# A power on GpSimd for 256 of the 16384 columns of each half-head

## The chip, the cores and the metric

The kernel runs on one core of one Trainium2 chip. A core has five engines that run side by side, each with its own instruction queue, and that wait for each other through semaphores: TensorE (PE, with its weight loads as PEld), VectorE (DVE), ScalarE (ACT), GpSimd (POOL) and SyncE (SP, which issues DMA transfers). The metric is the device time of one execution in microseconds (us); before the change it is 5151.27 us, the median of 3 runs from 5146.9 to 5152.4.

## What is computed

The reference is one transformer layer on x of 2 x 2048 x 256: attention with 16 heads of width 16, then a mixture of 16 routed and 2 shared experts. The attention does not use a softmax. For each head:

```python
q = _l2norm(to_heads(q)); k = _l2norm(to_heads(k)); v = to_heads(v)
cos = jnp.einsum('bhsd,bhtd->bhst', q, k)
g_dist = jnp.arccos(jnp.clip(cos, -1.0 + EPS, 1.0 - EPS)) * SPHERE_RADIUS
attn_score = (1.0 + g_dist / BANDWIDTH ** 0.5) ** (-D_INTRINSIC - ALPHA)   # power -3.2
n_r = jnp.sum(attn_score, axis=-1)
n_c = jnp.sum(attn_score, axis=-2)
k_tilde = (n_r ** (-A))[..., :, None] * attn_score * (n_c ** (-A))[..., None, :]
probs = k_tilde / jnp.maximum(jnp.sum(k_tilde, axis=-1, keepdims=True), 1e-12)
out = jnp.einsum('bhst,bhtd->bhsd', probs, v)
```

So each of the 2 x 16 heads needs an arccos and a power of -3.2 for 2048 x 2048 cosines.

## The kernel before

The work falls into a first block (norm, projections of q, k, v), the attention, and a last block (experts). The change is in the attention, which takes most of the time.

A head is cut into two half-heads of 1024 keys; there are 64 of them, numbered n = 4k + m, with m from 0 to 3 inside a period k. A half-head is X[:, m % 2]: 128 partitions by 8 tiles of 2048 columns, 16384 columns of fp32. X has two such buffers, so half-head n + 2 reuses the buffer of n.

One half-head goes through these steps, all in place in X:

- TensorE makes the cosines into PSUM (L1016), VectorE clips them into X (`clip`, L1197).
- GpSimd squares each tile (`square`, L1479), eight instructions of 2048 columns.
- ScalarE takes Ln(1 - c^2) in two pieces of four tiles (`logs`, L1526), then a sigmoid of -0.5 times it in four pieces (`halves`, L1537).
- TensorE makes the cosines again and VectorE multiplies them in (`mult`, L1211); that gives c / (1 + sqrt(1 - c^2)).
- ScalarE takes the arctangent in pieces of 4, 2 and 2 tiles (`angles`, L1545; semaphore `atan_ok`). With a the arctangent, the base of the power is 1 + pi/2 - 2a.
- ScalarE takes the power as Ln of the base over all 16384 columns at once (`scores`, L1553; scale -2, bias `theta_c`), then Exp with scale -3.2 in two pieces of four tiles (L1573). For some pieces of the late periods (`summed`), Exp runs tile by tile and sums its rows itself (L1569).
- VectorE sums each column of keys (`values`, L1221, waiting for `score_ok`), takes the reciprocal and weights the values (L1225, L1234); TensorE multiplies the weighted values with the scores (`add`, L1042).

The order on each engine is written out by hand in its `emit(k, m, beside)`. ScalarE does the scores of n, then logs, sigmoids and arctangents of n + 1. VectorE does the sums of n, the products of n + 1, and then the clips of n + 2. TensorE does the first cosines of n + 1, the eight sums of n, the other cosines of n + 1, and those of n + 2. GpSimd squares the tiles of n + 2 as they are clipped.

`beside` says what else is woven in. "weights" (k from 0 to 4) carries, beside each half-head, one block of 128 tokens of the first block's work and one expert's weights. VectorE then does the token's norms (`token_norms`, L1355 to L1377) between the products and the clips, GpSimd splits the normed rows into bf16 parts (`token_parts`, L1486 to L1492) ahead of its squares, and squares the next token's rows (L1504) behind them. This is so from n = 4 to 19 in GpSimd's order. "tail" (k from 8) carries a part of the last block's work.

ScalarE loads a table of functions before the sigmoids and before the scores of each half-head (L1537 and L1550 of the profile).

Of the kernel before, what the change touches and what calls it, by code (L numbers as in the profile page):

```python
# [5 lines left out]
def pre_ln_arccos_attention_moe_kernel(nc, x, w_qkv, b_qkv, w_out, b_out, centroids, expert_biases,  # L6
# [50 lines left out]
    with ctx:  # L57
# [6 lines left out]
        def sem(name):  # L64
            return ctx.enter_context(nc.semaphore(name))
# [22 lines left out]
        ident = sb("ident", [P, P], fp32)  # L88
        identb = sb("identb", [P, P], bf16)
        consts = sb("consts", [P, 4], fp32)  # L90
        one_c, theta_c, eps_c = consts[:, 0:1], consts[:, 1:2], consts[:, 2:3]


        flat = X[:, :, :, :].rearrange("p a b c -> p (a b c)")
# [163 lines left out]
        with nc.Block() as block:  # L258
            @block.gpsimd
            def _(pool):  # L260
                def load(g, m):
                    pool.dma_start(xin[m], x_rows[bass.ds(g * GT, GT), :].rearrange("(j p) d -> p j d", p=P)
                                   ).then_inc(x_in[m], 16)

                load(0, 0)
                load(1, 1)
                nc.gpsimd.memset(ident[:, :], 0.0).then_inc(made, 1)
                nc.gpsimd.memset(identb[:, :], 0.0).then_inc(made, 1)
                nc.gpsimd.memset(ones3[:, :], 1.0).then_inc(made, 1)
                nc.gpsimd.memset(one_c, 1.0).then_inc(made, 1)  # L270
                nc.gpsimd.memset(theta_c, 1.0 + PI / 2).then_inc(made, 1)
                nc.gpsimd.memset(eps_c, LN_EPS).then_inc(made, 1)
                nc.gpsimd.memset(vp[:, :, :], 0.0).then_inc(made, 1)
                pool.wait_ge(made, 7)
                for m in (ident, identb):
                    nc.gpsimd.affine_select(out=m[:, :], in_=m[:, :], compare_op=ALU.not_equal, fill=1.0,
                                            base=0, pattern=[[-1, P]], channel_multiplier=1).then_inc(made, 1)
                nc.gpsimd.memset(vp[:, :, 17:18], 1.0).then_inc(made, 1)

                for e in range(NR):  # L280
                    nc.gpsimd.memset(order[:, e:e + 1], float(NR - e)).then_inc(made, 1)
                nc.gpsimd.memset(gate2[:, :, NR:NX], 1.0 / NS).then_inc(made, 1)

                pool.wait_ge(b_in, 48)
                for i in range(3):
                    nc.gpsimd.tensor_copy(bias_part[i], bias_row).then_inc(bias_ok, 1)
                    pool.wait_ge(bias_ok, 2 * i + 1)
                    if i < 2:
                        nc.gpsimd.tensor_tensor(bias_row, bias_row, bias_part[i], ALU.subtract).then_inc(bias_ok, 1)
                        pool.wait_ge(bias_ok, 2 * i + 2)  # L290

                def remainder(k, j):
                    t = 2 * G * k + j
                    pool.wait_ge(hi_ok, t + 1)

                    wait(pool, low_ok, t - 1)
                    nc.gpsimd.tensor_tensor(rest[j % 2], qn[j % 2], parts[j % 4][:, 0, :],
                                            ALU.subtract).then_inc(rest_ok, 1)

                def low(k, j):  # L300
                    pool.wait_ge(mid_ok, 2 * G * k + j + 1)
                    nc.gpsimd.tensor_tensor(parts[j % 4][:, 2, :], rest[j % 2], parts[j % 4][:, 1, :],
                                            ALU.subtract).then_inc(low_ok, 1)

                def next_rows(k, m):

                    g = 2 * k + m
                    hold(pool, x_used, (g - 1) * G)
                    load(g, m % 2)

                def slot(k, j):
                    if j % G == 0 and real(k, j + 2 * G):
                        next_rows(k, j // G + 2)
                    on(remainder, k, j - 1)
                    on(low, k, j - 2)

                slots(pool, slot)
# [183 lines left out]

            @block.tensor
            def _(pe):
                pe.wait_ge(made, 11 + NR)
                pe.wait_ge(w_in, 16)
                for i in range(8):

# [115 lines left out]
        sums_ok = sem("sums_ok")  # L623
        atan_ok = sem("atan_ok")
        log2_ok = sem("log2_ok")
        score_ok = sem("score_ok")
        nc_ok = sem("nc_ok")
        vp_ok = sem("vp_ok")
# [85 lines left out]
        ATAN_PIECES = ((0, 4), (4, 6), (6, 8))  # L714
        EXP_PIECES = ((0, 4), (4, 8))
        LAST_PIECES = ((0, 4), (4, 7), (7, 8))

        def summed(m, beside, piece):

# [113 lines left out]
        def has(k, m):  # L833

            return not (isinstance(k, int) and 4 * k + m >= NB)
# [13 lines left out]
        def ends(k, m):  # L849

            return isinstance(k, int) and 4 * k + m == NB - 1

        with nc.Block() as block:
# [335 lines left out]
            def _(dve):  # L1189
# [23 lines left out]
                def values(k, m, piece, beside):  # L1213

                    n = 4 * k + m
                    a, b = (LAST_PIECES if ends(k, m) else EXP_PIECES)[piece]
                    dve.wait_ge(score_ok, n * len(EXP_PIECES) + piece + 1)
                    if not ends(k, m) and summed(m, beside, piece):
                        dve.sem_inc(sums_ok, 1)
                    elif not ends(k, m):  # L1220
                        nc.vector.reduce_sum(ncol[:, a:b], X[:, m % 2, a:b, :], AX.X).then_inc(sums_ok, 1)  # L1221
                        dve.wait_ge(sums_ok, n * len(EXP_PIECES) + piece + 1)

                    wait(dve, sum_ps, (n - 1) * BT + b)
                    nc.vector.reciprocal(vp[:, a:b, HD:HD + 1].rearrange("p t o -> p (t o)"), ncol[:, a:b]).then_inc(nc_ok, 1)  # L1225
                    dve.wait_ge(nc_ok, n * len(EXP_PIECES) + piece + 1)
                    if beside == "tail":
                        dve.wait_ge(v_in, 16)
                        own_v = late_v[:, m % 2 * BT + a:m % 2 * BT + b, bass.ds(2 * (k - SIDE) + m // 2, 1), :].rearrange(
                            "p t o d -> p t (o d)")  # L1230
                    else:
                        own_v = V[:, bass.ds(2 * k + m // 2, 1), m % 2 * BT + a:m % 2 * BT + b, :].rearrange(
                            "p o t d -> p (o t) d")
                    nc.vector.tensor_tensor(vp[:, a:b, 0:HD], own_v,  # L1234
                                            vp[:, a:b, HD:HD + 1].broadcast_to([P, b - a, HD]), ALU.mult).then_inc(vp_ok, 1)
# [239 lines left out]
            def _(pool):  # L1475
                def square(k, m, i):
                    pool.wait_ge(cos_ok, clips(4 * k + m, i))
                    own = X[:, m % 2, i, :]
                    nc.gpsimd.tensor_tensor(own, own, own, ALU.mult).then_inc(square_ok, 1)  # L1479

                def token_parts(t):

                    hold(pool, tk_qn, t)

                    hold(pool, tk_out, (t - 1) * 192 + 1)
                    nc.gpsimd.tensor_copy(tk_parts[:, 0, :], tk_qk).then_inc(tk_split, 1)  # L1486
                    hold(pool, tk_split, 3 * t - 2)
                    nc.gpsimd.tensor_tensor(tk_rest, tk_qk, tk_parts[:, 0, :], ALU.subtract).then_inc(tk_split, 1)
                    hold(pool, tk_split, 3 * t - 1)
                    nc.gpsimd.tensor_copy(tk_parts[:, 1, :], tk_rest).then_inc(tk_split, 1)  # L1490
                    hold(pool, tk_split, 3 * t)
                    nc.gpsimd.tensor_tensor(tk_parts[:, 2, :], tk_rest, tk_parts[:, 1, :], ALU.subtract).then_inc(tk_low, 1)  # L1492

                def emit(k, m, beside):
                    if beside == "weights" and old_token(k, m):
                        token_parts(expert(k, m))
                    if has(k, m + 2):
                        for i in range(BT):
                            square(k, m + 2, i)
                    if beside == "weights" and new_token(k, m):  # L1500
                        t = expert(k, m)

                        pool.wait_ge(tk_raw, t * 2 + 1)
                        nc.gpsimd.tensor_tensor(tk_rest, tk_qk, tk_qk, ALU.mult).then_inc(tk_sq, 1)  # L1504
# [5 lines left out]
                    nc.gpsimd.tensor_tensor(own, own, own, ALU.mult).then_inc(first_pool, 1)  # L1510
                for i in range(BT):
                    square(0, 1, i)
                periods(pool, emit)

            @block.scalar
            def _(act):
                def tiles(m, a, b):
                    return X[:, m % 2, a:b, :]

                def logs(k, m):  # L1520

# [25 lines left out]
                def scores(k, m, beside):  # L1547
# [1 line left out]
                    n = 4 * k + m  # L1549
                    nc.scalar.preload_act_table_set("natural_log_exp_and_others")  # L1550
                    act.wait_ge(atan_ok, (n + 1) * len(ATAN_PIECES))
                    own = tiles(m, 0, BT)
                    nc.scalar.activation(own, own, ACT.Ln, bias=theta_c, scale=-2.0).then_inc(log2_ok, 1)  # L1553
                    act.wait_ge(log2_ok, n + 1)
                    if ends(k, m):
# [8 lines left out]
                    for piece, (a, b) in enumerate(EXP_PIECES):  # L1564
                        if summed(m, beside, piece):
# [3 lines left out]
                                ins = nc.scalar.activation(own, own, ACT.Exp, scale=POWER, accum_out=ncol[:, i:i + 1])  # L1569
                            ins.then_inc(score_ok, 1)  # L1570
                            continue
                        own = tiles(m, a, b)
                        nc.scalar.activation(own, own, ACT.Exp, scale=POWER).then_inc(score_ok, 1)  # L1573

                def emit(k, m, beside):
# [465 lines left out]
```

## Time and profile before

| | |
|---|---|
| median of 3 runs | 5151.27 us (5146.9 to 5152.4) |
| profiled execution: its time, and its span | 5146.9 us, span 5146.9 us |
| ScalarE busy | 4788.7 us, 93% |
| VectorE busy | 4019.0 us, 78% |
| TensorE busy | 3071.5 us, 60% |
| GpSimd busy | 1944.5 us, 38% |

A line of the profile's groups gives source line, engine, operation, written and read names with shapes, and the count; then busy time and the mean duration of one in ns; then the idle time of the engine just ahead of the group and what ended it. A line of a timeline gives start and duration in us, and merges equal instructions that follow each other (x3); in brackets is the idle time ahead of it and its releaser. Busy time of an engine tells little by itself: what counts is which wait ends last in a stage.

### The profile page before, as it was taken

The numbers are of one execution on the slowest core, as the hardware profiler recorded it, in microseconds if no ns is written. First come the engines' busy times: TensorE is split into PE (matmuls) and PEld (weight loads), VectorE is DVE, ScalarE is ACT, GpSimd is POOL, SyncE is SP. The second block draws the span as 40 slices with busy tenths as digits, with TensorE's granted clock in tenths as the row PEclk, the third lists the DMA queues.
The fourth block names the chain that finished last, engine by engine and source line by source line (L and its number), as shares of the span: only waits on it lengthen the run. The fifth ranks groups of instructions, "written<-read, shape, count | busy, mean of one in ns | idle before, by whom it ended". The sixth has DMA issues, their size and how long they took to land.

```text
span 5146.9 us, 37934 instructions
## 1 busy us (share of the span) xinstructions
PE 3071.5 (60%) x10488; PEld 821.5 (16%) x10622; DVE 4019.0 (78%) x4298; ACT 4788.7 (93%) x1261; POOL 1944.5 (38%) x678
## 2 busy tenths in 40 slices
PE   5545555555555544564456666665666566565799
PEld 3001111111111100000011111111111111111344
DVE  5778888888888777787688777877877787778577
ACT  4999999999999999999999999999999999999521
POOL 3344335534543344433443344334433443344000
PEclk8677777777777677657767677686866867686799
DMA  2000010000000100000001101010100101010210
GB/s 93 1 10 22 20 29 27 23 25 21 28 24 24 32 9 11 10 9 4 12 30 31 31 27 37 14 41 10 48 15 27 35 27 37 6 49 2 83 32 13
DMA packets 98896, 132.56 MB, mean 26 GB/s; under 512 B 37095, under 2 KB 74614, under 8 KB 98743
## 3 DMA queue, kind: packets, MB, share of 16 engines
q1 hardware_dynamic: 98031, 128.34, 8.1%
q0 software_dynamic: 576, 2.10, 0.1%
q14 instruction: 111, 0.91, 0.1%
q8 instruction: 42, 0.69, 0.1%
q10 hardware_dynamic: 136, 0.52, 0.0%
HBM read 98.82 MB, written 31.98 MB: 25 GB/s over the span
## 4 chain that ended last, share of the span: by engine, by line
ACT 59%; issue 19%; DVE 11%; PE 8%; DMA 0%; DVEq 0%; SPq 0%; ACTq 0%
ACT X L1553 15%; ACT X L1526 12%; ACT X L1537 11%; ACT X L1545 10%; ACT X L1573 6%; PE psum L1792 3%; DVE ncol L1221 3%; DVE X L1211 3%; ACT X L1569 2%; DVE X L1197 2%; ACT L1537 1%; PE psum L1042 1%; PE psum L1016 1%; PE psum L1125 1%; PE psum L1057 1%
## 5 line engine op out<-in xcount | busy, mean ns | idle before, releaser
L1479 POOL TENSOR_TENSOR X<-X 128x2048 f32<-128x2048 f32 x504 | 1798.5, 3604 | 2082.5 <-DVE X L1197 2082.5
L1016 PE MATMUL psum<-stacks 128*128 128x512 bf16 x3962 | 1623.7, 502 | 991.9 <-DVE X L1211 460.7
L1211 DVE TENSOR_TENSOR X<-psum,X 128x1024 f32<-128x1024 f32 x1024 | 1189.2, 1217 | 473.6 <-ACT X L1537 446.7
L1197 DVE TENSOR_SCALAR X<-psum 128x1024 f32<-128x1024 f32 x1024 | 1196.5, 1217 | 140.5 <-PE psum L1016 109.8
L1042 PE MATMUL psum<-X,vp 128*32 128x512 f32 x4096 | 679.9, 828 | 974.3 <-DVE vp L1234 974.3
L1221 DVE TENSOR_REDUCE ncol<-X 128x4 f32<-128x8192 f32 x111 | 963.6, 8681 | 225.0 <-ACT X L1573 205.2
L1545 ACT ACTIVATE X<-X 128x4096 f32<-128x4096 f32 (+1 forms) x192 | 898.0, 4739 | 13.1 <-DVE X L1211 13.0
L1537 ACT ACTIVATE X<-X 128x4096 f32<-128x4096 f32 x256 | 904.8, 3605 | 0.7
L1553 ACT ACTIVATE X<-X,consts 128x16384 f32<-128x16384 f32 x64 | 892.9, 13951 | 0.8
L1526 ACT ACTIVATE X<-X,consts 128x8192 f32<-128x8192 f32 x126 | 889.7, 7108 | 0.0
L1573 ACT ACTIVATE X<-X 128x8192 f32<-128x8192 f32 x111 | 775.1, 7024 | 2.0
L1016 PEld LDWEIGHTS psum<-stacks 128*128 128x128 bf16 x4096 | 260.8, 104 | 2377.8 <-DVE X L1211 1209.1
L1042 PEld LDWEIGHTS psum<-X,vp 128*32 128x32 f32 x4096 | 155.9, 145 | 1473.1 <-DVE vp L1234 744.8
L1057 PE MATMUL psum<-V,u_t 128*128 128x512 f32 (+1 forms) x576 | 269.6, 599 | 4.4 <-DVE rows L1323 4.4
L1486 POOL CAST V<-V 128x512 bf16<-128x512 f32 x16 | 9.8, 611 | 642.0 <-DVE V L1372 642.0
L1792 PE MATMUL psum<-X 128*128 128x512 f32 (+1 forms) x576 | 246.7, 579 | 0.5 <-DVE X L1975 0.5
L1975 DVE SCALAR_TENSOR_TENSOR X<-psum,X 128x256 f32<-128x256 f32 x240 | 104.2, 478 | 60.7 <-PE psum L1792 56.7
L1323 DVE SCALAR_TENSOR_TENSOR rows<-psum,gate,rows 128x256 f32<-128x256 f32 x256 | 122.9, 480 | 24.8 <-PE psum L1057 20.2
L1057 PEld LDWEIGHTS psum<-V,u_t 128*128 128x128 f32 x576 | 113.7, 200 | 104.2 <-issue 76.8
L1792 PEld LDWEIGHTS psum<-X 128*128 128x128 f32 x576 | 108.7, 193 | 113.4 <-issue 99.5
L1569 ACT ACTIVATE X<-X 128x2048 f32<-128x2048 f32 x60 | 113.5, 1893 | 0.0
L1848 ACT ACTIVATE X<-psum 108x128 bf16<-108x128 bf16 x16 | 4.4, 278 | 92.6 <-PE psum L1782 92.6
(207 smaller groups left out, 1471.9 us busy)
## 6 DMA issues: line engine op xcount, KB each, us to landing
V<-expert_w SPq DMA_DIRECT2D x64, 512.0 KB, 3.6
stacks<-qk_parts SPq DMA_DIRECT2D x256, 64.0 KB
stacks<-qk_parts SPq DMA_DIRECT2D x62, 192.0 KB
head_out<-evac SPq DMA_DIRECT2D x32, 256.0 KB, 2.0
qk_parts<-X SPq DMA_DIRECT2D x48, 128.0 KB, 2.0
qk_parts<-V SPq DMA_DIRECT2D x192, 32.0 KB, 1.5
expert_w<-u_t SPq DMA_DIRECT2D x17, 256.0 KB, 2.6
rows<-in_L_ffn_Wr_dram SPq DMA_DIRECT2D x16, 256.0 KB, 2.9
```

The source lines that it names most:

```text
L1016: return nc.tensor.matmul(dst, stacks[:, 1, buf, keys:keys + P], stacks[:, 0, buf, q0:q0 + n], start=True, stop=True)
L1042: mm = nc.tensor.matmul(ps_sum[32 * j:32 * j + 32, :], vp[:, i, :], X[:, m % 2, i, j * 512:(j + 1) * 512], start=(m % 2 == 0 and i == 0), ...
L1197: nc.vector.tensor_scalar(X[:, m % 2, i, j * CW:(j + 1) * CW], ps_cos[j % 2], -CLIP, CLIP, ALU.max, ALU.min).then_inc(cos_ok, 1)
L1211: nc.vector.tensor_tensor(part, ps_cos[j % 2], part, ALU.mult).then_inc(cos_ok, 1)
L1221: nc.vector.reduce_sum(ncol[:, a:b], X[:, m % 2, a:b, :], AX.X).then_inc(sums_ok, 1)
L1479: nc.gpsimd.tensor_tensor(own, own, own, ALU.mult).then_inc(square_ok, 1)
L1526: nc.scalar.activation(own, own, ACT.Ln, bias=one_c, scale=-1.0).then_inc(log_ok, 1)
L1537: nc.scalar.activation(own, own, ACT.Sigmoid, scale=-0.5).then_inc(half_ok, 1)
L1545: nc.scalar.activation(own, own, ACT.Arctan).then_inc(atan_ok, 1)
L1553: nc.scalar.activation(own, own, ACT.Ln, bias=theta_c, scale=-2.0).then_inc(log2_ok, 1)
L1573: nc.scalar.activation(own, own, ACT.Exp, scale=POWER).then_inc(score_ok, 1)
L1792: mm = nc.tensor.matmul(dst, u_t[j % 2][:, kc, :], we_t[c][:, kc, :], start=(kc == 0), stop=(kc == KC - 1 and wide == 2 * D))
```

## The change

GpSimd takes the power of the first 256 columns of a half-head's first tile. As soon as the first arctangent piece is done, it makes the base with a tensor_scalar, waits for that, and raises it with a tensor_tensor whose second operand is a constant column, -3.2, broadcast. ScalarE's Ln and its first Exp start 256 columns later, and VectorE waits for `raised_ok` before the first sum. It is done for every half-head but the last (`powers`). In GpSimd's order the raise of n + 1 stands behind the token's parts and ahead of the squares of n + 2; for half-head 0 it stands behind the squares of half-head 1.

```diff
@@ -270,8 +270,9 @@
+                nc.gpsimd.memset(power_c, POWER).then_inc(made, 1)
                 nc.gpsimd.memset(vp[:, :, :], 0.0).then_inc(made, 1)
-                pool.wait_ge(made, 7)
+                pool.wait_ge(made, 8)
@@ -714,6 +717,12 @@
+        RAISED = 256
+
+        def powers(k, m):
+
+            return not ends(k, m)
@@ -1218,6 +1227,8 @@
                     elif not ends(k, m):
+                        if piece == 0:
+                            dve.wait_ge(raised_ok, n + 1)
                         nc.vector.reduce_sum(ncol[:, a:b], X[:, m % 2, a:b, :], AX.X).then_inc(sums_ok, 1)
@@ -1478,6 +1489,15 @@
+                def raise_scores(k, m):
+
+                    n = 4 * k + m
+                    hold(pool, atan_ok, n * len(ATAN_PIECES) + 1)
+                    own = X[:, m % 2, 0, 0:RAISED]
+                    nc.gpsimd.tensor_scalar(own, own, -2.0, 1.0 + PI / 2, ALU.mult, ALU.add).then_inc(base_ok, 1)
+                    pool.wait_ge(base_ok, n + 1)
+                    nc.gpsimd.tensor_tensor(own, own, power_c.broadcast_to([P, RAISED]), ALU.pow).then_inc(raised_ok, 1)
+
@@ -1494,6 +1514,8 @@
                     if beside == "weights" and old_token(k, m):
                         token_parts(expert(k, m))
+                    if has(k, m + 1) and powers(k, m + 1):
+                        raise_scores(k, m + 1)
                     if has(k, m + 2):
@@ -1510,12 +1532,16 @@
+                raise_scores(0, 0)
                 periods(pool, emit)
...
+                def past_raised(m, b):
+                    return X[:, m % 2, 0:b, :].rearrange("p t s -> p (t s)")[:, RAISED:b * S]
@@ -1549,7 +1575,7 @@
-                    own = tiles(m, 0, BT)
+                    own = past_raised(m, BT) if powers(k, m) else tiles(m, 0, BT)
                     nc.scalar.activation(own, own, ACT.Ln, bias=theta_c, scale=-2.0).then_inc(log2_ok, 1)
@@ -1569,7 +1595,7 @@
-                        own = tiles(m, a, b)
+                        own = past_raised(m, b) if a == 0 else tiles(m, a, b)
                         nc.scalar.activation(own, own, ACT.Exp, scale=POWER).then_inc(score_ok, 1)
```

## Rows read from the trace of the kernel before

**Rows 1.** The page, busy us of each engine, share of the span, instructions.
```profile
PE 3071.5 (60%) x10488; PEld 821.5 (16%) x10622; DVE 4019.0 (78%) x4298; ACT 4788.7 (93%) x1261; POOL 1944.5 (38%) x678
```

**Rows 2.** The page, the chain that ended last, by engine and by line.
```profile
ACT 59%; issue 19%; DVE 11%; PE 8%; DMA 0%; DVEq 0%; SPq 0%; ACTq 0%
ACT X L1553 15%; ACT X L1526 12%; ACT X L1537 11%; ACT X L1545 10%; ACT X L1573 6%; PE psum L1792 3%; DVE ncol L1221 3%; DVE X L1211 3%; ACT X L1569 2%; DVE X L1197 2%; ACT L1537 1%; PE psum L1042 1%; PE psum L1016 1%; PE psum L1125 1%; PE psum L1057 1%
```

**Rows 3.** Waits of ScalarE and VectorE: us in total, times, longest.
```profile
ACT X L1545 <- DVE X L1211: 13.0, 9, 2.4
...
DVE X L1211 <- ACT X L1537: 446.7, 64, 17.0
```

**Rows 4.** Groups of instructions by line and shape, ScalarE.
```profile
L1553 ACT ACTIVATE X<-X,consts 128x16384 f32<-128x16384 f32 x64 | 892.9, 13951 | 0.8
L1526 ACT ACTIVATE X<-X,consts 128x8192 f32<-128x8192 f32 x126 | 889.7, 7108 | 0.0
L1573 ACT ACTIVATE X<-X 128x8192 f32<-128x8192 f32 x111 | 775.1, 7024 | 2.0
...
L1545 ACT ACTIVATE X<-X 128x8192 f32<-128x8192 f32 x64 | 449.1, 7017 | 13.1 <-DVE X L1211 13.0
```

**Rows 5.** Timeline of the plain stage, one half-head.
```profile
2005.72 14.03 ACT L1545 ACTIVATE X<-X 128x8192 f32<-128x8192 f32 x3
...
2016.57 28.51 POOL L1479 TENSOR_TENSOR X<-X 128x2048 f32<-128x2048 f32 x8 [43.83 <-DVE X L1197]
...
2021.06 13.95 ACT L1553 ACTIVATE X<-X,consts 128x16384 f32<-128x16384 f32 x1
...
2042.10 8.69 DVE L1221 TENSOR_REDUCE ncol<-X 128x4 f32<-128x8192 f32 x1 [9.78 <-ACT X L1573]
2048.89 14.12 ACT L1526 ACTIVATE X<-X,consts 128x8192 f32<-128x8192 f32 x2
...
2093.71 13.95 ACT L1553 ACTIVATE X<-X,consts 128x16384 f32<-128x16384 f32 x1
```

**Rows 6.** Timelines of ScalarE, GpSimd and VectorE, one half-head with token work.
```profile
1056.34 14.04 ACT L1545 ACTIVATE X<-X 128x8192 f32<-128x8192 f32 x3 [2.44 <-DVE X L1211]
...
1099.53 14.12 ACT L1526 ACTIVATE X<-X,consts 128x8192 f32<-128x8192 f32 x2
...
1131.52 14.04 ACT L1545 ACTIVATE X<-X 128x8192 f32<-128x8192 f32 x3 [2.42 <-DVE X L1211]
...
1072.08 0.61 POOL L1486 CAST V<-V 128x512 bf16<-128x512 f32 x1 [42.26 <-DVE V L1372]
...
1076.11 28.52 POOL L1479 TENSOR_TENSOR X<-X 128x2048 f32<-128x2048 f32 x8
...
1118.77 2.35 DVE L1211 TENSOR_TENSOR X<-psum,X 128x1024 f32<-128x1024 f32 x2 [1.15 <-ACT X L1537]
1124.61 15.93 DVE L1211 TENSOR_TENSOR X<-psum,X 128x1024 f32<-128x1024 f32 x14 [3.48 <-PE psum L1016]
```

**Rows 7.** Timeline of ScalarE, the Ln that begin the token stage and end it.
```profile
481.00 13.95 ACT L1553 ACTIVATE X<-X,consts 128x16384 f32<-128x16384 f32 x1
...
1657.78 13.95 ACT L1553 ACTIVATE X<-X,consts 128x16384 f32<-128x16384 f32 x1
```

**Rows 8.** Groups of instructions by line and shape, GpSimd; waits of GpSimd.
```profile
L1479 POOL TENSOR_TENSOR X<-X 128x2048 f32<-128x2048 f32 x504 | 1798.5, 3604 | 2082.5 <-DVE X L1197 2082.5
...
L1488 POOL TENSOR_TENSOR V<-V 128x512 f32<-128x512 f32 x16 | 18.5, 1158 | 2.9 <-POOL V L1486 2.9
...
L1486 POOL CAST V<-V 128x512 bf16<-128x512 f32 x16 | 9.8, 611 | 642.0 <-DVE V L1372 642.0
...
POOL V L1488 <- POOL V L1486: 2.9, 16, 0.2
```

**Rows 9.** Timeline of VectorE, first and last of 15 steps of one token norm.
```profile
1067.67 0.18 DVE L1363 TENSOR_SCALAR small<-small 128x33 f32<-128x33 f32 x1
...
1070.79 0.19 DVE L1370 TENSOR_TENSOR small<-small 128x33 f32<-128x33 f32 x1
```

More of the change, by code:

```diff
@@ L90, in pre_ln_arccos_attention_moe_kernel @@
         consts = sb("consts", [P, 4], fp32)
-        one_c, theta_c, eps_c = consts[:, 0:1], consts[:, 1:2], consts[:, 2:3]
+        one_c, theta_c, eps_c, power_c = consts[:, 0:1], consts[:, 1:2], consts[:, 2:3], consts[:, 3:4]
         flat = X[:, :, :, :].rearrange("p a b c -> p (a b c)")
@@ L503, in _ @@
             def _(pe):
-                pe.wait_ge(made, 11 + NR)
+                pe.wait_ge(made, 12 + NR)
                 pe.wait_ge(w_in, 16)
@@ L625, in pre_ln_arccos_attention_moe_kernel @@
         log2_ok = sem("log2_ok")
+        base_ok = sem("base_ok")
+        raised_ok = sem("raised_ok")
         score_ok = sem("score_ok")
```

## The prediction

> **What bounds the kernel now.** The busy shares come first [rows 1]: ScalarE has 4788.7 of 5146.9 us, VectorE 78%, GpSimd 38%. Then the chain that ended last, by engine and by line [rows 2]: the reader should see that ScalarE's five passes over X (L1553, L1526, L1537, L1545, L1573) lead it, and that VectorE's work at L1221 and L1211 stands in it with 3% each, so some stretch is not ScalarE's. The waits tell how much [rows 3]: before the arctangents (L1545) ScalarE waited for VectorE's products 9 times, 13.0 us in all, while VectorE waited 446.7 us for ScalarE's sigmoids. Last come two timelines, one half-head of the plain stage [rows 5] and one of the stage in which VectorE and GpSimd also prepare a token block [rows 6].
>
> In the plain stage ScalarE has no gap: from one second logarithm to the next it is 2093.71 - 2021.06 = 72.65 us [rows 5], and whatever leaves its queue is gained. In the token stage the half-head shown takes 1131.52 - 1056.34 = 75.18 us [rows 6], and its arctangent waited 2.44 us for VectorE. Over all 16 half-heads with token work, from 481.00 to 1657.78, the mean is 73.55 us [rows 7], 0.9 over ScalarE's own 72.65.
>
> **What leaves ScalarE.** Per half-head, 256 columns fewer in the Ln of L1553 and 256 fewer in the first Exp of L1573. The rate comes from two sizes of Ln: (13.951 - 7.108) / 8192 = 0.835 ns a column; Exp at 8192 columns takes 7.024, about the same [rows 4]. So 2 x 256 x 0.835 = 0.428 us per half-head. The instruction count stays. It applies to 63 of the 64 half-heads, all but the last. The 47 outside the token stage are ScalarE-bound: 47 x 0.428 = 20.1 us. In the token stage ScalarE waits for VectorE in about half the cases, so I count 1.5 us of the possible 16 x 0.428 = 6.8.
>
> **What is added.** VectorE gets one wait for the power before the first column sum of each half-head (L1221). Queued behind it are both sums, the reciprocals, the weighted values for which TensorE's sums wait, and the next products. In the plain stage the sum starts at 2042.10 [rows 5], while the power may start at the end of the first arctangent, 2005.72 + 7.02 = 2012.74 [rows 4, 5]: 29 us later. The wait itself is an instruction more on VectorE; on the 16 token half-heads I allow 1 us in all. The extra memset at the start lies beside the loading.
>
> GpSimd gets a scaling of 256 columns, a wait for its own result, and the power; together C. No row shows a power on GpSimd. The wait and the scaling have near rows: 0.18 us from one GpSimd operation to its dependent, and 0.61 us for a one-input pass over 512 columns, of which I take 0.4 for 256 [rows 8]. The power is the open term, bounded by the rows like this.
>
> From below: it is a TENSOR_TENSOR, as the squares are. These take 1.158 us at 512 columns and 3.604 at 2048, so 1.592 ns a column and 0.34 fixed [rows 8]; 256 columns are 0.34 + 0.41 = 0.75 us, and C = 0.75 + 0.18 + 0.4 = 1.3 us. Less than a plain two-input pass I exclude, since it has the same two inputs to read.
>
> From above: this kernel writes one power out itself, the -1/2 of the token norms, as 15 elementary steps from L1363 to L1370 [rows 9]. If GpSimd's power is a chain of such steps, each costing a pass of 0.41 us over 256 columns, 15 make 6.1 us and C = 7.0; a logarithm and an exponential of 15 steps each make 12.2 us and C = 13.2.
>
> I take the lower end, C near 1.3, since the row of the same instruction on the same engine is the nearest; the chain is an analogy from another engine. I keep both ends.
>
> **What hides C.** The raise stands ahead of the eight squares in GpSimd's order, so every us of it can push the squares, and the first logarithm of the next half-head but one (L1526, second half) needs the eighth square.
>
> In the plain stage GpSimd is free from 2012.74; the squares take 28.51 us, and the second log piece starts at 2048.89 + 7.06 = 2055.95. So 2055.95 - 2012.74 - 28.51 = 14.7 us are free, 14.3 once ScalarE is 0.43 faster [rows 5]. Up to C = 14.3 nothing is late there; I carry this to the 47.
>
> In the token stage the raise stands behind the token parts, which start only when VectorE's norms are done (1072.08) and end at 1076.1; by then the first tile has been clipped. The whole of C lies in front of the squares. They end at 1076.11 + 28.52 = 1104.63, and the second log piece starts at 1099.53 + 7.06 = 1106.59: 1.96 us free. A later log moves the sigmoids and with them VectorE's first product (1118.77), whose 2.35 us end at 1121.12; the other products start at 1124.61 whatever it does, because TensorE's column sums stand between. That frees 3.49 more [rows 6]. So this half-head pays from C = 5.45, and a ring through GpSimd lasts 75.18 - 5.45 + C = 69.7 + C. Against the mean of 73.55 the 16 pay 16 x (C - 3.85). At C = 1.3 they pay nothing.
>
> **Sum.** -20.1 - 1.5 + 1 = -21 us, rounded. The profiled execution took 5146.9 us, its span, which is 4.4 below the median of 5151.27: 5126 for it, 5130 against the median.
>
> **A rule that speaks against it.** The squares show 1.592 ns a column for a two-input pass [rows 8]. The Trainium skill, GPSIMD Engine Reference, section "Performance pitfalls for Q7 kernels", says that a chain of dependent fp32 operations costs 4 cycles per element and step, and its "Specifications" give a clock of 1.2 GHz. By that, 15 dependent steps would be an estimated 50 ns a column, 12.8 us for 256, and the sum +130 us in place of -21; no row here shows such a chain on GpSimd. It is the case for the first rival below.
>
> **Rivals.**
>
> *GpSimd becomes the bound in the token stage (slower).* The power is a chain of steps, C exceeds what those 16 half-heads can hide, and the squares hold up the second log piece there. It decides from 16 x (C - 3.85) = 21, which is C = 5.2, or about 18 ns a column for the power. At C = 7.0 it is 16 x 3.2 - 20 = +31 us, 5183; at C = 13.2 it is 16 x 9.3 - 20 = +129, 5281. For it: 1.96 us of slack [rows 6], and 15 steps for a simpler power [rows 9]. Against it: no GpSimd arithmetic row is dearer than about 2.3 ns a column [rows 8].
>
> *Gain and loss cancel (no change).* The same mechanism with C from 4.5 to 5.8: within 10 us of the 5151 of before.
>
> *GpSimd late everywhere (much slower).* From C = 14.3 the other 47 pay too. At 50 steps, C = 21.3: 16 x 17.5 + 47 x (7.0 - 0.4) = +590 us, about 5740. For it: only that no row bounds a software power; against it: C = 14.3 is 13.7 us for the power, 54 ns a column, 34 times the 1.592 of a plain pass [rows 8].
>
> That ScalarE wouldn't get faster by its 512 columns I leave out: the two sizes of Ln fit a constant rate [rows 4].
>
> **How the numbers follow.** About 0.2%, 10 us, is what a measurement of this kernel can tell from no change. Forecast (C under 4.5): 0.45. Cancelling: 0.13. First rival, C from 5.8 to 14.3: 0.29. Late everywhere: 0.13. So faster 0.45, same 0.13, slower 0.42. The likeliest case alone runs from 5122 (all 63 half-heads gain 0.428 us, -27, and 2 for measurement) to 5141 (C = 4.5). The range reaches from there over the first rival to its 30 steps, 5281, and a little more: 5122 to 5290, leaving out the last case and the ends.
>
> **What would show it.** L1553 near 13.74 us and L1573's first piece near 6.81; Ln to Ln 72.22 us in the plain stage; on GpSimd the new TENSOR_TENSOR under 4 us; and no wait of L1526 for L1479. A power of 5 us or more, with ScalarE's L1526 waiting for the squares between 481 and 1660 us, means the first rival; such waits after 1660 us mean the third. A wait of L1221 for GpSimd would be a step that I count at nothing.

## The result, and the profile after

The changed kernel takes 7009.98 us against 5150.77 before (the median of four runs now), a ratio of 1.3607 (95% interval 1.3591 to 1.3624): 36% slower. The forecast of 5130 was wrong, and so was the range, which ended at 5290. The mechanism that came was one of the rivals, "GpSimd late everywhere", which had a chance of 0.13.

The page of the changed kernel, busy us and share of the span by engine, and under it the chain that ended last; they answer to [rows 1] and [rows 2]:

```profile
PE 3165.3 (45%) x10488; PEld 820.8 (12%) x10622; DVE 4215.4 (60%) x4298; ACT 4774.8 (68%) x1261; POOL 4556.5 (65%) x805
...
POOL 38%; issue 34%; ACT 15%; DVE 6%; PE 4%; POOLq 1%; DMA 0%; SPq 0%; DVEq 0%
POOL X L1490 25%; POOL X L1499 11%; ACT X L1563 8%; ACT X L1571 5%; DVE X L1220 3%; PE psum L1818 2%; ACT X L1552 1%; ACT L1563 1%; PE psum L1025 1%; PE psum L1066 0%; POOL X L1497 0%; POOLq L1488 0%; POOL V L1508 0%; DVE ncol L1232 0%; PE psum L1783 0%
```

ScalarE's five passes led the chain before; now GpSimd's squares (L1490, before L1479) and the power (L1499) do. GpSimd's busy time has gone from 1944.5 to 4556.5 us. Its groups, with those of ScalarE that answer to [rows 4], by line and shape (count, then busy us and mean ns of one, then idle time ahead and what ended it):

```profile
L1499 POOL TENSOR_TENSOR X<-X,consts 128x256 f32<-128x256 f32 x63 | 2590.5, 41119 | 5.2
L1490 POOL TENSOR_TENSOR X<-X 128x2048 f32<-128x2048 f32 x504 | 1796.0, 3601 | 22.0 <-DVE X L1206 22.0
L1497 POOL TENSOR_SCALAR X<-X 128x256 f32<-128x256 f32 x63 | 25.7, 408 | 1375.7 <-ACT X L1571 1375.7
...
L1552 ACT ACTIVATE X<-X,consts 128x8192 f32<-128x8192 f32 x126 | 897.5, 7123 | 1867.8 <-POOL X L1490 1867.8
L1579 ACT ACTIVATE X<-X,consts 128x16128 f32<-128x16128 f32 x63 | 865.5, 13738 | 0.8
...
L1599 ACT ACTIVATE X<-X 128x7936 f32<-128x7936 f32 x63 | 429.6, 6818 | 2.0
```

One power of 256 columns takes 41.119 us, where I had counted 0.75 and bounded it at 12.2, two functions of 15 steps. ScalarE's two shorter passes came out as worked out: 13.951 - 13.738 = 0.213 and 7.024 - 6.818 = 0.206 us. But ScalarE now waits 1867.8 us ahead of its first logarithms (L1552, before L1526) for GpSimd's squares, and the kernel is 1859 us slower. Before, it never waited there.

The timelines show the path. First a plain half-head of the changed kernel, ScalarE, GpSimd and VectorE (answers to [rows 5]; start and duration in us):

```profile
3054.00 14.03 ACT L1571 ACTIVATE X<-X 128x8192 f32<-128x8192 f32 x3
...
3069.35 13.74 ACT L1579 ACTIVATE X<-X,consts 128x16128 f32<-128x16128 f32 x1
...
3117.10 7.13 ACT L1552 ACTIVATE X<-X,consts 128x8192 f32<-128x8192 f32 x1 [20.24 <-POOL X L1490]
3131.33 7.12 ACT L1552 ACTIVATE X<-X,consts 128x8192 f32<-128x8192 f32 x1 [7.11 <-POOL X L1490]
...
3169.15 13.74 ACT L1579 ACTIVATE X<-X,consts 128x16128 f32<-128x16128 f32 x1
...
3061.21 0.41 POOL L1497 TENSOR_SCALAR X<-X 128x256 f32<-128x256 f32 x1 [29.72 <-ACT X L1571]
3061.70 41.12 POOL L1499 TENSOR_TENSOR X<-X,consts 128x256 f32<-128x256 f32 x1
3102.79 28.51 POOL L1490 TENSOR_TENSOR X<-X 128x2048 f32<-128x2048 f32 x8
...
3102.85 8.69 DVE L1232 TENSOR_REDUCE ncol<-X 128x4 f32<-128x8192 f32 x1 [22.62 <-POOL X L1499]
```

The raise starts at 3061.21, at the end of the first arctangent piece, and the squares at 3102.79: C, the scaling, the wait and the power together, is 41.58 us. They run 28.51, the second log piece can start only when they end (3131.30), and the half-head takes 3169.15 - 3069.35 = 99.80 us instead of 72.65. Now a half-head of the token stage, ScalarE and GpSimd (answers to [rows 6]):

```profile
1468.41 13.74 ACT L1579 ACTIVATE X<-X,consts 128x16128 f32<-128x16128 f32 x1
...
1527.86 7.13 ACT L1552 ACTIVATE X<-X,consts 128x8192 f32<-128x8192 f32 x1 [31.93 <-POOL X L1490]
1542.09 7.12 ACT L1552 ACTIVATE X<-X,consts 128x8192 f32<-128x8192 f32 x1 [7.11 <-POOL X L1490]
...
1579.91 13.74 ACT L1579 ACTIVATE X<-X,consts 128x16128 f32<-128x16128 f32 x1
...
1471.97 0.41 POOL L1497 TENSOR_SCALAR X<-X 128x256 f32<-128x256 f32 x1
1472.46 41.12 POOL L1499 TENSOR_TENSOR X<-X,consts 128x256 f32<-128x256 f32 x1
1513.55 28.51 POOL L1490 TENSOR_TENSOR X<-X 128x2048 f32<-128x2048 f32 x8
```

It takes 1579.91 - 1468.41 = 111.50 us. Put C = 41.58 into the prediction's own rings: 69.7 + 41.6 = 111.3 in the token stage, and in the plain stage 72.22 + (41.6 - 14.3) = 99.5. Summed, 16 x (111.3 - 73.55) + 47 x (99.5 - 72.65) = 604 + 1262 = 1866 us, against 1859 measured. So the places and the slack were right, and one price was wrong by a factor of 55.

VectorE has long waits of its own. Its two longest in the changed kernel (us in total, times, longest):

```profile
DVE X L1220 <- ACT X L1563: 1309.0, 63, 26.4
DVE ncol L1232 <- POOL X L1499: 1065.9, 63, 49.3
```

Its products (L1220) wait 1309.0 us for ScalarE's sigmoids, 446.7 before. Its first column sum (L1232, before L1221) waits 1065.9 us for the power, which the prediction counted at nothing. Whether that wait or the late squares set the time is what the experiments had to tell apart.

### The profile page after: what moved, and what is told of

The parts are those of the page before. It is cut to its first block, busy times and chain, and to the rows that moved or that the text cites. A ratio compares the mean times of both kernels' runs of the same rounds, so it can differ in the third digit from the quotient of the medians.

```text
span 7008.0 us, 38273 instructions
## 1 busy us (share of the span) xinstructions
PE 3165.3 (45%) x10488; PEld 820.8 (12%) x10622; DVE 4215.4 (60%) x4298; ACT 4774.8 (68%) x1261; POOL 4556.5 (65%) x805
## 4 chain that ended last, share of the span: by engine, by line
POOL 38%; issue 34%; ACT 15%; DVE 6%; PE 4%; POOLq 1%; DMA 0%; SPq 0%; DVEq 0%
POOL X L1490 25%; POOL X L1499 11%; ACT X L1563 8%; ACT X L1571 5%; DVE X L1220 3%; PE psum L1818 2%; ACT X L1552 1%; ACT L1563 1%; PE psum L1025 1%; PE psum L1066 0%; POOL X L1497 0%; POOLq L1488 0%; POOL V L1508 0%; DVE ncol L1232 0%; PE psum L1783 0%
## 5 line engine op out<-in xcount | busy, mean ns | idle before, releaser
L1499 POOL TENSOR_TENSOR X<-X,consts 128x256 f32<-128x256 f32 x63 | 2590.5, 41119 | 5.2
L1025 PE MATMUL psum<-stacks 128*128 128x512 bf16 x3962 | 1707.4, 524 | 1781.0 <-DVE X L1220 1246.0
L1552 ACT ACTIVATE X<-X,consts 128x8192 f32<-128x8192 f32 x126 | 897.5, 7123 | 1867.8 <-POOL X L1490 1867.8
L1220 DVE TENSOR_TENSOR X<-psum,X 128x1024 f32<-128x1024 f32 x1024 | 1197.1, 1220 | 1315.5 <-ACT X L1563 1309.0
L1490 POOL TENSOR_TENSOR X<-X 128x2048 f32<-128x2048 f32 x504 | 1796.0, 3601 | 22.0 <-DVE X L1206 22.0
L1232 DVE TENSOR_REDUCE ncol<-X 128x4 f32<-128x8192 f32 x111 | 963.5, 8680 | 1065.9 <-POOL X L1499 1065.9
L1051 PE MATMUL psum<-X,vp 128*32 128x512 f32 x4096 | 700.9, 850 | 1957.6 <-DVE vp L1245 1957.6
L1497 POOL TENSOR_SCALAR X<-X 128x256 f32<-128x256 f32 x63 | 25.7, 408 | 1375.7 <-ACT X L1571 1375.7
L1579 ACT ACTIVATE X<-X,consts 128x16128 f32<-128x16128 f32 x64 | 879.5, 13742 | 0.8
L1599 ACT ACTIVATE X<-X 128x7936 f32<-128x7936 f32 (+1 forms) x111 | 761.8, 6903 | 2.0
L1245 DVE TENSOR_TENSOR vp<-V,vp 128x64 f32<-128x64 f32 x129 | 221.3, 1715 | 22.1 <-DVE vp L1236 20.9
```

Of the source, the lines that this page charges most:

```text
L1025: return nc.tensor.matmul(dst, stacks[:, 1, buf, keys:keys + P], stacks[:, 0, buf, q0:q0 + n], start=True, stop=True)
L1051: mm = nc.tensor.matmul(ps_sum[32 * j:32 * j + 32, :], vp[:, i, :], X[:, m % 2, i, j * 512:(j + 1) * 512], start=(m % 2 == 0 and i == 0), ...
L1220: nc.vector.tensor_tensor(part, ps_cos[j % 2], part, ALU.mult).then_inc(cos_ok, 1)
L1499: nc.gpsimd.tensor_tensor(own, own, power_c.broadcast_to([P, RAISED]), ALU.pow).then_inc(raised_ok, 1)
L1552: nc.scalar.activation(own, own, ACT.Ln, bias=one_c, scale=-1.0).then_inc(log_ok, 1)
```

## The experiments

There are two theories. The **queue theory** says that the power's own time on GpSimd pushes the squares behind it, and everything else stands as in the sum. The **wait theory** says that the wait of the column sum for the power makes sums, products and the next half-head late. Beside them stands the question what the 41 us are: a price per column, or one per call.

### The power replaced by a multiplication

```diff
-nc.gpsimd.tensor_tensor(own, own, power_c.broadcast_to([P, RAISED]), ALU.pow)
+nc.gpsimd.tensor_tensor(own, own, power_c.broadcast_to([P, RAISED]), ALU.mult)
```

> The changed kernel with a multiplication in place of the power on GpSimd (same operands, same 256 columns, same waits); it leaves the power out, so those columns hold no scores. Queue theory (the power's own 41.1 us on GpSimd push the squares back, everything else is as in the sum): GpSimd's part is 1.3 us and hidden, ScalarE keeps its 0.43 us per half-head, so 5130 us, 21 under the kernel before, and no wait of the logarithm for the squares. Wait theory (the new wait ahead of the column sum costs by itself): above 5151, with waits of the sum for GpSimd.

Measured: 5124.43 us, ratio 0.9947 (0.9934 to 0.9961). The multiplication took 0.61 us, and no logarithm waited for squares. Same instructions, same operands, same waits, but no scores in those columns: the whole loss is the power's own time. The gain between the medians is 27 us, by the interval 20 to 34. It can't be told by that whether 47 or all 63 half-heads gained their 0.428 us (20 or 27 us in all); the profiled executions tell more. The second logarithms that begin and end the token stage in this run (answers to [rows 7]):

```profile
478.87 13.74 ACT L1579 ACTIVATE X<-X,consts 128x16128 f32<-128x16128 f32 x1
...
1655.52 13.74 ACT L1579 ACTIVATE X<-X,consts 128x16128 f32<-128x16128 f32 x1
```

That is 1176.65 us for the 16 half-heads, against 1657.78 - 481.00 = 1176.78 before: the token stage gained 0.1 us, less than the 1.5 counted. The 20 us lie in the other 47.

### Half the columns

```diff
-RAISED = 256
+RAISED = 128
```

> The changed kernel with 128 columns in place of 256. Queue theory with a price per column (160.6 ns): the power takes 20.6 us, the raise 21.2; plain half-heads 72.4 + (21.2 - 14.5) = 79.1 us, token half-heads 69.7 + 21.2 = 90.9, in all 47 x 6.5 + 16 x 17.4 = 583 more than before: about 5735. Fixed price per call: the power stays at 41 us and the time at 7010. Wait theory (the time comes from the column sum that waits for the power): the power is ready before the sum would start in the plain stage (2012.7 + 21.2 = 2033.9 against 2042.1), so the time falls back to about 5140.

Measured: 5718.65 us, ratio 1.110 (1.108 to 1.112). The power and the waits of ScalarE in this run:

```profile
L1499 POOL TENSOR_TENSOR X<-X,consts 128x128 f32<-128x128 f32 x63 | 1305.3, 20719 | 5.2
```

```profile
ACT X L1552 <- POOL X L1490: 588.3, 78, 11.7
```

The price goes by column, (41.119 - 20.719) / 128 = 159.4 ns each, with 0.3 us fixed. The wait theory's 5140 is far off, the queue theory's 5735 is within 0.3%. Half the columns leave a third of the loss, since the plain stage hides the first 14.3 us of either raise.

### A power that nobody reads, ahead of the squares

The kernel before, with the raise of 256 columns on a tile `side` of its own; ScalarE takes all columns and nothing waits for the power but the next one.

```diff
+nc.gpsimd.tensor_scalar(side[:, :], side[:, :], 0.5, 1.0, ALU.mult, ALU.add).then_inc(base_ok, 1)
+pool.wait_ge(base_ok, n + 1)
+nc.gpsimd.tensor_tensor(side[:, :], side[:, :], power_c.broadcast_to([P, 256]), ALU.pow).then_inc(raised_ok, 1)
...
+if has(k, m + 1) and not ends(k, m + 1):
+    raise_aside(k, m + 1)
 if has(k, m + 2):
     for i in range(BT):
         square(k, m + 2, i)
```

> The kernel before, whose ScalarE still takes all 16384 columns, with the scaling and the power of 256 columns added on GpSimd on a tile of their own that nobody reads, at the same place ahead of the squares. Queue theory: plain half-heads 72.65 + (41.7 - 14.7) = 99.65 us, token half-heads 69.7 + 41.7 = 111.4, so 5151 + 47 x 27.0 + 16 x 37.9 = 7026 us, as slow as the change. Wait theory: no wait for the power exists, so 5151.

Measured: 6995.73 us, ratio 1.3579 (1.3554 to 1.3604), as slow as the change but for 14 us. Waits of ScalarE:

```profile
ACT X L1544 <- POOL X L1484: 1849.3, 124, 32.0
```

There is no wait of a sum for a power here, yet the same wait of the logarithms (here L1544) for the squares (L1484). The wait theory falls as the cause of the loss: VectorE's 1065.9 us in the changed kernel were time that it had anyway, and without that wait it spends them ahead of its products instead (2229.7 us of waiting there, against 1309.0). It does own a small part of the change. At the first half-head the changed kernel's column sum waits 49.3 us for the power, the products come late, and so does one arctangent:

```profile
272.72 14.05 ACT L1571 ACTIVATE X<-X 128x8192 f32<-128x8192 f32 x3 [25.25 <-DVE X L1220]
```

That happens once in the changed kernel and never in this run. The run also shows why the scores that ScalarE saved didn't come off the 7010. The plain ring goes from the first arctangent piece over the raise (41.6), the squares (28.5), the second log piece (7.1), the table load and the sigmoids (1.3 + 14.1) back to the arctangent (7.0): 99.6 us, in which the Ln and Exp of the scores don't occur.

### The same power behind the squares

```diff
-if has(k, m + 1) and not ends(k, m + 1):
-    raise_aside(k, m + 1)
 if has(k, m + 2):
     for i in range(BT):
         square(k, m + 2, i)
...
+if has(k, m + 1) and not ends(k, m + 1):
+    raise_aside(k, m + 1)
```

> As the run before, but the unread power stands behind the squares (and behind the token's square) in GpSimd's order. Queue theory: it is the place that costs. GpSimd's own work is 28.5 + 41.7 = 70.2 us in a plain half-head, under its 72.65, so nothing is late there; in a token half-head 4.0 + 28.5 + 1.0 + 41.7 = 75.2 us against 73.55, a few us late: 16 x 2 = 30, so about 5180 us. If a power on GpSimd slows the other engines whenever it runs, or GpSimd's total work is what counts: 5300 or more, with longer VectorE or ScalarE instructions.

Measured: 5167.32 us, ratio 1.0030 (1.0019 to 1.0041). The same 63 powers of 41.1 us cost 16 us behind the squares and 1844 ahead of them. GpSimd in the plain stage of this run:

```profile
2038.24 28.51 POOL L1484 TENSOR_TENSOR X<-X 128x2048 f32<-128x2048 f32 x8 [2.17 <-DVE X L1202]
2066.72 0.41 POOL L1492 TENSOR_SCALAR side<-side 128x256 f32<-128x256 f32 x1
2067.21 41.12 POOL L1494 TENSOR_TENSOR side<-side,consts 128x256 f32<-128x256 f32 x1
2111.40 28.51 POOL L1484 TENSOR_TENSOR X<-X 128x2048 f32<-128x2048 f32 x8 [3.08 <-DVE X L1202]
```

GpSimd is busy nearly all the time and still waits 2 to 3 us for the next clip. In the plain stage it had the room for a power of 41 us; it had it at the wrong time. The 16 us lie in the token stage, whose 16 half-heads take 1196.3 us against 1176.8. A power that is used can't stand there without holding up the sum: by [rows 5] its base is ready at the first arctangent and its result is summed 29 us later, less than 41. No run tries it.

### What a power costs by itself

Seven operations at the end of the attention, each waiting for the one ahead.

```diff
+paid(1, 256, power_c.broadcast_to([P, 256]), ALU.mult)
+paid(2, 64, power_c.broadcast_to([P, 64]), ALU.pow)
...
+paid(5, 512, power_c.broadcast_to([P, 512]), ALU.pow)
+paid(6, 256, two_c[:, :].broadcast_to([P, 256]), ALU.pow)
+paid(7, 256, power_c[0:16, :].broadcast_to([16, 256]), ALU.pow, 16)
```

> The kernel before with seven GpSimd operations added at the end of the attention, each waiting for the one ahead, on tiles of their own that nobody reads: a multiplication and a power of 256 columns, powers of 64, 128 and 512, a power of 256 with exponent 2, and one on 16 of the 128 partitions. A price per column: 0.32 us + 159.4 ns a column from the two sizes known so far, so 10.5, 20.7, 41.1 and 81.9 us; the multiplication 0.6 us. If the routine takes a short way for a simple exponent, the power of 2 is far cheaper; if it goes through the partitions one by one, 16 partitions cost less than 128, and if all partitions are done side by side, the same. Its whole time is longer only because these operations stand ahead of the last block.

Measured: 5304.73 us in a single run, longer because the last block waits for these operations. By line and shape (the 256 of exponent -3.2 are left out, since that row averages them with the multiplication):

```profile
L1525 POOL TENSOR_TENSOR dst_p<-src_p,consts 128x512 f32<-128x512 f32 x1 | 81.9, 81915 | 0.1
...
L1525 POOL TENSOR_TENSOR dst_p<-src_p,two_c 128x256 f32<-128x256 f32 x1 | 41.1, 41115 | 0.1
L1525 POOL TENSOR_TENSOR dst_p<-src_p,consts 16x256 f32<-16x256 f32 x1 | 41.1, 41105 | 0.1
L1525 POOL TENSOR_TENSOR dst_p<-src_p,consts 128x128 f32<-128x128 f32 x1 | 20.7, 20722 | 0.1
L1525 POOL TENSOR_TENSOR dst_p<-src_p,consts 128x64 f32<-128x64 f32 x1 | 10.6, 10555 | 0.1
```

From 64 to 512 columns it is (81.915 - 10.555) / 448 = 159.3 ns a column. The exponent doesn't matter, 2 costs what -3.2 does; 16 partitions cost what 128 do. That is 100 times the 1.592 ns a column that I had for the squares [rows 8], for the same instruction name.

### 64 columns, and 64 columns ahead of the token's parts

```diff
-RAISED = 256
+RAISED = 64
```

> The changed kernel with 64 columns. The raise takes about 10.9 us (10.5 for the power). Queue theory with the two hiding places of the prediction: hidden in the 47 half-heads outside the token stage (under 14.3), where ScalarE gains 64 x 2 x 0.835 ns = 0.107 us each, 5 us in all; in the token stage the ring is 69.7 + 10.9 = 80.6 against 73.55, 16 x 7.1 = 113. So 5260 us, and ScalarE's logarithms wait for squares only between 480 and 1780 us. Rival, the hidden time is the same in all stages: 5146, or, if nothing hides it, 5151 + 63 x 10.9 = 5838.

Measured: 5254.7 us, ratio 1.0198 (1.0182 to 1.0213). ScalarE in the token stage of this run:

```profile
1068.32 7.12 ACT L1552 ACTIVATE X<-X,consts 128x8192 f32<-128x8192 f32 x1 [0.70 <-POOL X L1490]
1082.55 7.12 ACT L1552 ACTIVATE X<-X,consts 128x8192 f32<-128x8192 f32 x1 [7.11 <-POOL X L1490]
```

In the plain stage, at 2524.77, both log pieces run without a wait. So the two stages hide different times, as the prediction's rings had it; what its first rival describes happens at 64 columns. Then the same 64 columns with two calls exchanged:

```diff
+if has(k, m + 1) and powers(k, m + 1):
+    raise_scores(k, m + 1)
 if beside == "weights" and old_token(k, m):
     token_parts(expert(k, m))
-if has(k, m + 1) and powers(k, m + 1):
-    raise_scores(k, m + 1)
```

> As the run before, with the raise ahead of the token's parts in GpSimd's order. In the token stage GpSimd is free from the end of the first arctangent (1063.4) to the token's parts (1072.1), 8.7 us, so only some 2.2 of the 10.9 us push the squares, under the 3.85 that those half-heads hide. Queue theory: nothing is late anywhere and 5 to 6.7 us are gained, about 5145, which a measurement can hardly tell from no change. If the order ahead of the token's parts doesn't matter: 5260 as in the run before.

Measured: 5148.06 us, ratio 0.9988 (0.9979 to 0.9997). The order alone is worth 107 us. What remains is 2.3 us between the medians, a gain of 1.5 to 11 us by the interval, where 5 to 6.7 were expected. Not quite everything is hidden: in the profiled execution the token stage takes 1182.9 us against 1176.8 before. A column adds 0.16 us to the raise, and the plain stage hides 14.3 us of it, so by the sum 64 columns, with their 10.9 us, are within some 20 of all that GpSimd's power can do here.

### The power as a polynomial

With the raise ahead of the token's parts, 256 columns again, and the score's fourth root as four quadratic factors of the arctangent, then two squarings.

```diff
+nc.gpsimd.tensor_scalar(z, own, LEAD, None, ALU.mult)
+for j in range(4):
+    nc.gpsimd.tensor_scalar(f[j], own, FACTORS[j][0], FACTORS[j][1], ALU.mult, ALU.add)
+nc.gpsimd.tensor_tensor(z, z, own, ALU.mult)
+for j in range(4):
+    nc.gpsimd.tensor_tensor(f[j], f[j], z, ALU.add)
+nc.gpsimd.tensor_tensor(f[0], f[0], f[1], ALU.mult)
+nc.gpsimd.tensor_tensor(f[2], f[2], f[3], ALU.mult)
+nc.gpsimd.tensor_tensor(f[0], f[0], f[2], ALU.mult)
+nc.gpsimd.tensor_tensor(f[1], f[0], f[0], ALU.mult)
+nc.gpsimd.tensor_tensor(own, f[1], f[1], ALU.mult)
```

> 256 columns again, raise ahead of the token's parts, and the power computed without the power operation: the fourth root of the score as a polynomial of degree 8 in the arctangent, written as four quadratic factors, then two squarings; 5 tensor_scalar and 10 tensor_tensor operations on GpSimd (relative error of a score up to 2.8e-4). By the rows 5 x 0.41 + 10 x 0.61 to 0.75 + some 8 waits of 0.18 = 9.6 to 11 us against the power's 41.1. Queue theory: hidden nearly everywhere, as with 64 columns, and ScalarE gains 0.428 us per half-head: 5124 to 5131, as with the multiplication. Rival, the waits between the operations cost more than shown and the raise takes over 15 us: 5151 or more, with logarithms waiting for squares in all stages.

Measured: 5178.7 us, ratio 1.0057 (1.0043 to 1.0071). That is not the queue theory's time; it is in the rival's, but not by the rival's cause, since the raise is no longer than planned and nothing is late in the plain stage. The raise takes 10.5 us (2056.78 to 2067.24) as planned, a quarter of the power's time, and the plain half-head is 72.23 us with no wait. The token stage lost it: its 16 half-heads take 1221.9 us against 1176.8 before. Waits of ScalarE, all of them there (logarithms here L1575, squares L1494, arctangents L1594, products L1224):

```profile
ACT X L1594 <- DVE X L1224: 33.1, 15, 4.2
ACT X L1575 <- POOL X L1494: 32.0, 16, 2.3
```

Before, the arctangents waited 13.0 us for products [rows 3]. VectorE's steps of the token norms, by line:

```profile
L1382 DVE TENSOR_TENSOR small<-small 128x33 f32<-128x33 f32 x45 | 26.9, 598 | 1.5
L1384 DVE TENSOR_SCALAR small<-small 128x33 f32<-128x33 f32 x45 | 22.8, 507 | 1.5
L1383 DVE TENSOR_TENSOR small<-small 128x33 f32<-128x33 f32 x45 | 16.3, 362 | 1.6
L1385 DVE TENSOR_TENSOR small<-small 128x33 f32<-128x33 f32 x45 | 12.8, 284 | 1.6
```

In the kernel before, the three TENSOR_TENSOR took 0.193 to 0.194 us and the TENSOR_SCALAR 0.18, and so they did in the run before this, whose power of 10.5 us stood at the same place. They run while GpSimd does the raise. Beside the polynomial's short operations, all of VectorE's steps on these 33 columns take 101.5 us together, against 42.4 beside the power: 3.9 us more for each norm. The norms end later, and GpSimd, done with the raise, waits 16 times, 24.7 us in all, for a norm ahead of the token's parts; in the run before it never did. VectorE's own later work, the products among it, stands behind the norms in its queue. The expectation had looked for the cost in the waits between GpSimd's operations; the longer instructions are VectorE's.

### The polynomial outside the token stage

```diff
+def powers(k, m, beside):
+    return not ends(k, m) and beside != "weights"
```

> The polynomial of 256 columns, only in the 46 half-heads whose scores lie outside the token stage. Contention theory (beside the polynomial VectorE's two-input steps of the token norms were 0.3 to 0.6 us instead of 0.19, which made the token stage late): without it there nothing is late, the raise of 10.5 us is hidden under 14.3, and ScalarE gains 46 x 0.428 = 19.7 us: 5131, ratio 0.9962. If the waits in the token stage had another cause that goes through the whole attention: 5150 or more.

Measured: 5124.34 us, ratio 0.9958 (0.9945 to 0.9972). The two-input steps of the norms are back at 0.194 us, and ScalarE waits once for a square, 1.7 us. That the loss lay in the token stage is shown. That the longer VectorE steps made it is what the two raises of equal length point to, one with them and one without; their price alone was not taken out.

```diff
-RAISED = 256
+RAISED = 320
```

> As the run before with 320 columns: raise about 12.5 us, still under the 14.3 that a plain half-head hides, gain 46 x 0.534 = 24.6 us: 5126, ratio 0.9952. If the hidden time is smaller than worked out (say 12): waits of the logarithms for the squares appear in the plain stage, and the time is at that of 256 columns or over it.

Measured: 5123.46 us, ratio 0.9954 (0.9940 to 0.9968), not to be told from 256 columns. Both beat the kernel before, by 0.4%, and the change; they replace the power by an approximation, with an error worked out as up to 2.8e-4 of a score, on 1.6% to 2% of the columns of 46 half-heads.

## Why the prediction was wrong, by its own steps

- **What bounds the kernel**: held. ScalarE bounds the plain stage; with the multiplication a half-head there takes 72.23 us instead of 72.65.
- **What leaves ScalarE**: 0.428 us per half-head held (0.213 + 0.206 measured). The token stage's share was, if anything, too high: 1.5 us counted, 0.1 gained in the trace of the multiplication.
- **What is added**: the step that failed. "I take the lower end, C near 1.3, since the row of the same instruction on the same engine is the nearest." C was 41.58. Engine, instruction name and the number of inputs were the same for the squares and the power; the function was not, and it set the price. The 1.592 ns a column was itself drawn from two kinds of operation, a square of one tensor and a difference of two [rows 8]; squares of 256 and 320 columns, 0.612 and 0.719 us in the last two runs, give 1.67. That changes nothing in the outcome. The bound from above failed too: two functions of 15 steps were held to be the dearest case, 12.2 us, and the power took 41.1, the time of some 100 passes over the columns. (Its sums, C = 7.0 and 13.2, are 0.3 to 0.4 us over what their terms give, 6.7 and 12.8.) The cost of a function that no row shows had been given an upper end by analogy alone.
- **What hides C**: held in both stages, to 0.3 us a half-head (99.80 us against 99.5, 111.50 against 111.3), and again at 64 and 128 columns.
- **The rule against it**: the power's price per column is 159.3 ns in the rows of the power by itself. The Trainium skill, GPSIMD Engine Reference, section "Performance pitfalls for Q7 kernels", would make of 15 dependent steps an estimated 50 ns; no run here shows of how many steps the power is made. The rule pointed the right way, a third of the way.
- **The wait at the column sum**, counted at nothing: it was 1065.9 us of idle time, but it cost only 25 us, once, at the first half-head; without it the unread power is as slow.
- **The chances**: the mechanism that came, lateness in all stages, had 0.13, and stood outside the range with the words that no row bounds a software power. That sentence should have set the range: with both ends open, 16 x (C - 3.85) + 47 x (C - 14.3) grows by 63 us for each us of C.

## What to carry to other kernels

An operation's name and engine don't give its price: where no row shows the function itself, measure one instance beside the work before the plan rests on it, or leave the range open upwards. Ask of an engine with idle time when it is idle: the same 41 us cost 16 us behind the squares and 1844 ahead of them. And a few elementary operations whose price is on a row can replace a function whose price is not: 15 of them took 10.5 us where the power took 41.1. Look then at what they slow down beside them.

## What the runs showed of the hardware

- A power on GpSimd costs 159.3 ns a column in fp32, whatever the exponent (-3.2 or 2) and whether on 16 or 128 partitions; a multiplication of 256 columns costs 0.61 us, the power 41.1.
- VectorE's operations with two operands in SBUF are longer beside GpSimd's squares and beside the short operations of the polynomial, and not beside its power. In the changed kernel the weighting of the values, which now runs beside the squares, went from 242 to 1739 ns (the same 127 instructions, line L1234 before, L1245 after):

```profile
L1245 DVE TENSOR_TENSOR vp<-V,vp 128x64 f32<-128x64 f32 x127 | 220.9, 1739 | 22.0 <-DVE vp L1236 20.9
```

In the run with the unread power behind the squares, where it ran beside the power, it took 0.23 us, as in the plain stage before. VectorE's products, with one operand in PSUM, and its clips kept their 1.22 us in the changed kernel and in the polynomial's run, and its column sums their 8.68. The norms' TENSOR_SCALAR, with one tensor as input, went from 0.18 to 0.51 us in the polynomial's run, so two operands are not the only condition. The Trainium skill, GPSIMD Engine Reference, section "Key points", says that GpSimd shares its SBUF interfaces with VectorE and that they contend when VectorE's instruction has two SBUF inputs or runs in a 2-port perf mode. For two inputs the trace agrees, with 1.74 us in the mean for an instruction that took 0.24, though not beside the power; in which mode the TENSOR_SCALAR ran no run here shows.
